# GpSimd takes over raw forms of the right operand and two quadrant sums per pair in the last aggregation

**Profiler page.** How to read it: one execution, slowest core, us unless ns; L and a number is a source line. 1 busy time by engine, 2 the same in 40 slices (tenths; PEclk the granted TensorE clock), 3 DMA queues, 4 the chain that set the end, 5 groups by cost and what they waited for, 6 DMA issues and landing times. The chain is left out here.

```text
span 576.2 us, 9553 instructions
## 1 busy us (share of the span) xinstructions
PE 568.8 (99%) x3092; PEld 494.7 (86%) x3092; DVE 390.1 (68%) x507; ACT 285.4 (50%) x861; POOL 53.9 (9%) x58
## 2 busy tenths in 40 slices
PE   8999999999999999999999999999999899999997
PEld 6887888888888888888888888888889899999997
DVE  6888647565565546975644435539599998779772
ACT  4577797677677673433232422135826333333330
POOL 0333411113113111000000000000000000000000
PEclk9999999999999999999999999999999999999999
DMA  7997989756757557799966766622225444442411
GB/s 231 243 204 150 245 248 292 201 163 217 198 164 219 145 180 185 191 231 242 221 200 175 208 188 196 192 73 73 74 91 165 125 150 130 147 146 79 144 38 36
DMA packets 79679, 97.94 MB, mean 170 GB/s; under 512 B 6176, under 2 KB 55328, under 8 KB 77344
## 3 DMA queue, kind: packets, MB, share of 16 engines
q1 hardware_dynamic: 77056, 92.95, 57.8%
q0 software_dynamic: 2304, 4.20, 4.3%
q10 hardware_dynamic: 288, 0.39, 0.2%
HBM read 76.55 MB, written 20.97 MB: 169 GB/s over the span
## 5 line engine op out<-in xcount | busy, mean ns | idle before, releaser
L407 PE MATMUL acc<-act_hi,blk_hi 128*128 128x512 f32 (+2 forms) x768 | 275.2, 358 | 0.5 <-DVE blk_lo L906 0.5
L409 PE MATMUL acc<-act_hi,blk_lo 128*128 128x512 f32 (+2 forms) x768 | 275.0, 358 | 0.0
L408 PE MATMUL acc<-act_lo,blk_hi 128*128 128x512 f32 (+2 forms) x768 | 275.0, 358 | 0.0
L906 DVE TENSOR_TENSOR blk_lo<-tr,blk_hi 128x1024 fp32r<-128x1024 f32 (+2 forms) x79 | 114.3, 1448 | 79.4 <-ACT blk_hi L726 60.3
L407 PEld LDWEIGHTS acc<-act_hi,blk_hi 128*128 128x128 f32 x768 | 145.1, 189 | 21.7 <-issue 0.7
L409 PEld LDWEIGHTS acc<-act_hi,blk_lo 128*128 128x128 f32 x768 | 145.1, 189 | 21.4
L408 PEld LDWEIGHTS acc<-act_lo,blk_hi 128*128 128x128 f32 x768 | 145.1, 189 | 21.2
L643 ACT ACTIVATE blk_hi<-tr 128x128 fp32r<-128x128 f32 x256 | 75.3, 296 | 39.2 <-issue 18.7
L726 ACT CAST blk_hi<-tr 128x1024 fp32r<-128x1024 f32 x32 | 33.7, 1052 | 111.6 <-PE acc L409 101.8
L817 ACT CAST blk_hi<-tr 128x1024 fp32r<-128x1024 f32 x29 | 30.3, 1051 | 46.3 <-PE acc L409 37.3
L643 ACT ACTIVATION_READ_ACCUMULATOR blk_hi<-tr 128x1 f32 x256 | 48.0, 187 | 0.0
(11 more groups left out here) (115 smaller groups left out, 584.1 us busy)
## 6 DMA issues: line engine op xcount, KB each, us to landing
tr<-adj_t_blocks SPq DMA_DIRECT2D x50, 512.0 KB, 4.5
nat<-in_adj_dram SPq DMA_DIRECT2D x64, 256.0 KB, 5.8
adj_t_blocks<-tr SPq DMA_DIRECT2D x16, 1024.0 KB, 3.9
nat<-in_adj_dram SPq DMA_DIRECT2D x128, 128.0 KB, 3.0
late<-adj_t_blocks SPq DMA_DIRECT2D x10, 512.0 KB, 5.1
res<-in_L_gnn_bias_dram POOLq DMA_DIRECT2D x16, 256.0 KB, 10.2
out_dram<-res SPq DMA_DIRECT2D x62, 64.0 KB, 3.0
res<-in_x_dram SPq DMA_DIRECT2D x8, 256.0 KB, 7.4
```

Source lines behind the costliest of these rows:

```text
L407: nc.tensor.matmul(dst, w[0], a[0], start=first, stop=False)
L408: nc.tensor.matmul(dst, w[0], a[1], start=False, stop=False)
L409: return nc.tensor.matmul(dst, w[1], a[0], start=False, stop=last)
L906: nc.vector.tensor_tensor(lo, raw, hi.bitcast(fp32), ALU.subtract).then_inc(s_blo, 1)
```

**Starting point.**

| | us |
|---|---|
| median of 3 runs | 578.68 |
| profiled execution, its own time | 578.03 |
| its span in the profile | 576.2 |
| TensorE (PE) busy | 568.8 (99% of the span) |
| VectorE (DVE) busy | 390.1 (68%) |
| ScalarE (ACT) busy | 285.4 (50%) |
| GpSimd (POOL) busy | 53.9 (9%) |
| stretch 440 to 480 us: TensorE, VectorE, ScalarE, GpSimd busy | 38.55, 36.48, 14.83, 0 |
| stretch 480 to 520 us: the same | 40.00, 33.64, 15.24, 0 |

**Task.**

```python
def layer0(x, adj, weight, bias):      # x: 2048 x 512, adj: 2048 x 2048, weight: 512 x 512, fp32
    h = relu(layernorm(x))
    return x + adj @ (h @ weight) + bias

def layer1(x, adj):
    h = relu(layernorm(x))
    a = (adj + adj.T) * 0.5 + eye(2048)
    deg = sum(a, axis=1)
    dinv = where(deg > 0, deg ** -0.5, 0)
    z = (dinv[:, None] * a * dinv[None, :]) @ h
    return x + adj @ z                 # this product is the last aggregation
```

**Patch.** GpSimd, idle in this stage before, runs a new function `late_raws`, which makes T1 to T4 of the second group; VectorE no longer does. It starts once the low half of the twelfth tile of z is there. T2 and T4 are made in two steps each, with `s_tpart` counting the first steps. Then, for the pairs 1 to 6, GpSimd makes the sums P1 and P3 (`pair_sum`), and VectorE keeps P2 and P4. For pair 0, VectorE still makes all four sums. The counter `s_praw` is replaced by one semaphore for each of P1 to P4.

```diff
@@ -223,9 +223,10 @@
         s_ch = sem("s_dve_chain")
         s_quad = {a: sem("s_" + a) for a in ("A11", "A12", "A21", "A22")}
         s_traw = sem("s_t_raw")
+        s_tpart = sem("s_t_part")
         s_thi = sem("s_t_hi")
         s_tlo = sem("s_t_lo")
-        s_praw = sem("s_p_raw")
+        s_p = {a: sem("s_" + a) for a in ("P1", "P2", "P3", "P4")}
         s_form = sem("s_form_done")
         s_m1 = sem("s_m1_copied")
         s_taken = sem("s_product_taken")
@@ -335,7 +336,7 @@
             wait_low(0, "N7")
             load_quad(1, "A21")
             wait_low(0, "M2")
-            sp.wait_ge(s_praw, 4)
+            sp.wait_ge(s_p["P4"], 1)
             load_quad(1, "A22")
             sp.wait_ge(s_tlo, 6)
             load_quad(1, "A11")
@@ -345,7 +346,7 @@
                 wait_low(q - 2, "N3")
                 load_quad(q, "A21")
                 wait_low(q - 1, "N6")
-                sp.wait_ge(s_praw, 4 * q)
+                sp.wait_ge(s_p["P4"], q)
                 load_quad(q, "A22")
                 store(2 * q - 1, s_taken, 7 * (q - 2) + 6)
                 wait_low(q - 1, "N7")
@@ -398,6 +399,41 @@
             with pool.Fori(0, NT // 2) as i:
                 add_cols(2 * i, 0)
                 add_cols(2 * i + 1, 1)
+
+            def late_raws():
+                u, l = z_tiles(1)
+                t1, t2, t3, t4 = (raw_form(name, 1) for name in ("T1", "T2", "T3", "T4"))
+                pool.wait_ge(s_traw, 4)
+                pool.wait_ge(s_alo, 2 * NT + H + G)
+                nc.gpsimd.tensor_tensor(t2, nxt[:, u, E:], nxt[:, u, 0:E], ALU.subtract).then_inc(s_tpart, 1)
+                nc.gpsimd.tensor_tensor(t1, nxt[:, u, 0:E], nxt[:, u, E:], ALU.subtract).then_inc(s_traw, 1)
+                pool.wait_ge(s_alo, 3 * NT)
+                pool.wait_ge(s_tpart, 1)
+                nc.gpsimd.tensor_tensor(t2, t2, nxt[:, l, E:], ALU.subtract).then_inc(s_traw, 1)
+                nc.gpsimd.tensor_tensor(t4, nxt[:, l, E:], t4, ALU.subtract).then_inc(s_tpart, 1)
+                pool.wait_ge(s_traw, 6)
+                pool.wait_ge(s_tpart, 2)
+                nc.gpsimd.tensor_tensor(t4, t4, t1, ALU.add).then_inc(s_traw, 1)
+                nc.gpsimd.tensor_tensor(t3, nxt[:, l, E:], nxt[:, u, E:], ALU.subtract).then_inc(s_traw, 1)
+
+            def pair_sum(q, name):
+                h = homes[q]
+                pool.wait_ge(s_quad["A21"], 16 * (q + 1))
+                if name == "P1":
+                    pool.wait_ge(s_quad["A22"], 16 * (q + 1))
+                    pool.wait_ge(s_p["P2"], q)
+                    pool.wait_ge(s_blo, SPLIT_Q + 7 * q - 2)
+                    a, b = h["A21"], h["A22"]
+                else:
+                    pool.wait_ge(s_quad["A11"], 16 * (q + 1))
+                    pool.wait_ge(s_p["P1"], q + 1)
+                    a, b = h["A11"], h["A21"]
+                nc.gpsimd.tensor_tensor(h[name], a, b, ALU.add).then_inc(s_p[name], 1)
+
+            late_raws()
+            for q in range(1, PAIRS):
+                pair_sum(q, "P1")
+                pair_sum(q, "P3")
 
 
         @block.tensor
@@ -809,7 +845,7 @@
                 if raw in s_quad:
                     act.wait_ge(s_quad[raw], 16 * (q + 1))
                 else:
-                    act.wait_ge(s_praw, 4 * q + int(raw[1]))
+                    act.wait_ge(s_p[raw], q + 1)
                 if f < S:
                     act.wait_ge(s_acc, TILE3 + 1 + f // 2)
                 else:
@@ -1162,33 +1198,32 @@
 
                 h = homes[q]
                 if name == "P1":
-                    dve.wait_ge(s_quad["A21"], 16 * (q + 1))
-                    dve.wait_ge(s_quad["A22"], 16 * (q + 1))
-                    if q > 0:
-                        dve.wait_ge(s_blo, SPLIT_Q + 7 * q - 2)
+                    dve.wait_ge(s_quad["A21"], 16)
+                    dve.wait_ge(s_quad["A22"], 16)
                     a, b = h["A21"], h["A22"]
                 if name == "P2":
                     dve.wait_ge(s_quad["A11"], 16 * (q + 1))
-                    dve.wait_ge(s_praw, 4 * q + 1)
+                    dve.wait_ge(s_p["P1"], q + 1)
                     if q == 0:
                         dve.wait_ge(s_acc, TILE3 + 1)
                     else:
                         dve.wait_ge(s_blo, SPLIT_Q + 7 * q - 1)
                     a, b = h["P1"], h["A11"]
                 if name == "P3":
-                    dve.wait_ge(s_praw, 4 * q + 2)
+                    dve.wait_ge(s_p["P2"], 1)
                     a, b = h["A11"], h["A21"]
                 if name == "P4":
                     dve.wait_ge(s_quad["A12"], 16 * (q + 1))
-                    dve.wait_ge(s_praw, 4 * q + 3)
+                    dve.wait_ge(s_p["P2"], q + 1)
+                    dve.wait_ge(s_p["P3"], q + 1)
                     dve.wait_ge(s_blo, SPLIT_Q + 7 * q + 1)
                     a, b = h["A12"], h["P2"]
-                nc.vector.tensor_tensor(h[name], a, b, ALU.add).then_inc(s_praw, 1)
+                nc.vector.tensor_tensor(h[name], a, b, ALU.add).then_inc(s_p[name], 1)
 
             def split_form(q, name):
                 f = 7 * q + FORMS.index(name)
                 if RAW[name] == "P2":
-                    dve.wait_ge(s_praw, 4 * q + 4)
+                    dve.wait_ge(s_p["P4"], q + 1)
                 split_block(SPLIT_Q + f, unit(blk_hi, f % S), unit(blk_lo, f % S), homes[q][RAW[name]])
 
             def done(q, name):
@@ -1238,9 +1273,6 @@
                 nc.vector.tensor_tensor(upper(q, 1), upper(q, 1), product_of(q, "N3"), ALU.add).then_inc(s_taken, 1)
 
             n += 4
-            first_raw(1)
-            second_raw(1, 5)
-            fourth_raw(1, 6)
             take_out(0, FIRST)
             split_t("T2", 1, 4)
             raw_p(0, "P1")
@@ -1249,7 +1281,6 @@
             raw_p(0, "P3")
             raw_p(0, "P4")
             split_form(0, "N6")
-            third_raw(1)
             take_out(1, FIRST + 1)
             split_t("T3", 1, 5)
             split_form(0, "N7")
@@ -1263,12 +1294,10 @@
             split_t("T4", 1, 8)
             split_form(0, "N3")
             take_n5(0)
-            raw_p(1, "P1")
             raw_p(1, "P2")
             take_c11(0)
             split_form(1, "M1")
             take_c21(0)
-            raw_p(1, "P3")
             raw_p(1, "P4")
             split_form(1, "N6")
             split_form(1, "N7")
@@ -1279,8 +1308,6 @@
                 more = q + 1 < PAIRS
                 split_form(q, "N5")
                 take_u2(q, n)
-                if more:
-                    raw_p(q + 1, "P1")
                 split_form(q, "N4")
                 take_u3(q, n)
                 split_form(q, "N3")
@@ -1289,7 +1316,6 @@
                 take_c11(q)
                 if more:
                     split_form(q + 1, "M1")
-                    raw_p(q + 1, "P3")
                 take_n5(q)
                 if more:
                     raw_p(q + 1, "P4")
```

**Estimate beforehand.** The prediction took TensorE to bound the last aggregation. VectorE, nought to 6.5 us later from blocking less removed work, would give TensorE 4 us of new waits, none recovered: 582.5 us, range 577.5 to 587.0.

**After the run.** Change in run time: +1.3%.

| | before | after |
|---|---|---|
| median, us | 578.48 (577.76 to 579.45, 4 runs) | 585.72 (584.31 to 587.36, 4 runs) |
| profiled execution: its own time and span, us | 578.03, 576.2 | 585.38, 583.6 |
| busy, us: TensorE, VectorE, ScalarE, GpSimd | 568.8, 390.1, 285.4, 53.9 | 572.1, 396.6, 285.6, 100.3 |
| VectorE instructions with a duration | 507 | 491 |

The change makes the kernel slower: ratio 1.0127, 95% interval 1.0114 to 1.0140, 7.2 us. VectorE has 16 instructions fewer and is nevertheless busy 6.5 us longer; that alone says that its other instructions became longer.

What follows compares the result with a forecast made beforehand.

Steps and rivals of the forecast that it cites:

- What can be won: Last aggregation, change from first pair to second: TensorE's waits for low halves; at most about 1.4 us, giving 577.2 us.
- The main cause: VectorE between 418 and 455 us: stands behind GpSimd adds while both read SBUF; 7.3 to 13.8 us of blocking.
- The price of GpSimd's add: GpSimd add of 1024 columns, priced by no row: bounds of 1.22 us (VectorE's time) and 2.3 us (eight selects).
- How late VectorE gets: Between 418 and 455 us: 7.3 to 13.8 us blocking against 7.3 us removed; nought to 6.5 us later, nearer upper end.
- New waits of TensorE: Last aggregation: VectorE's small lead used up, so 4 us of new waits, none recovered later because TensorE is full.
- its lead of 1.95 us at N6: First pair: N6's low half is done at 430.77 us, 1.95 us before its product starts at 432.72 us.
- the sum itself: Whole kernel: 4 us of new TensorE waits, none recovered, leading to 582.5 us; no term for the clock.
- Later pairs: Pairs after the early ones: VectorE has lead enough to hide two blocked sums each.

**Why the prediction was right in direction, and 3 us short.**

**What can be won.** The prediction said that TensorE bounds this stage and that VectorE costs it at most 1.4 us, 0.50 and 0.94 us of waits at the change from the first pair to the second. The trace of the kernel before shows no other wait of TensorE there. In the changed kernel both are gone, but just ahead of them TensorE stands for 2.49 us, in which VectorE catches up; that relieving VectorE wins the 1.4 us is not shown by any run.

**The main cause** of the 7.2 us, as predicted: VectorE and GpSimd exclude each other while VectorE's instruction reads two SBUF tensors and GpSimd adds from SBUF. With the kernel before left whole and GpSimd only adding at about the same places into a tile that nobody reads, the time rose to 586.2 us (one run) from 578.7, and VectorE's instructions with two SBUF inputs took about 2 us instead of 1.22. In the changed kernel an instruction of 0.69 us with two SBUF inputs lasts 2.44 us beside a GpSimd add, while the one before it, which reads PSUM, keeps 0.41 us. With only the pair sums moved to GpSimd, VectorE waited for nothing of GpSimd's ahead of TensorE's one wait, and the blocking alone, 3.85 us in two instructions, made TensorE wait 2.9 us; that kernel took 581.2 us. The Trainium skill, SBUF — State Buffer, section "Who interferes with whom", says that a VectorE instruction with two SBUF inputs contends with a GpSimd instruction that reads SBUF and that one with at most one does not, outside two-port modes, which it says `tensor_tensor` lacks; the traces agree, with 0.42 us to 1.59 us for the first kind and 0.42 us unchanged for the second.

The other explanation is that VectorE waits for results of GpSimd. As the changed kernel ran, this made up much of the first of TensorE's two new waits: VectorE began the low half of T2 (its subtraction that splits T2 for TensorE) 4.25 us later than before, because it stood until GpSimd had made T4, and was then blocked for 2.1 us. But with that wait cut to what it needs, the low half of T2 started 3.8 us earlier and the kernel still took 585.0 us instead of 585.7, because it and the two instructions behind it were blocked instead, 2.33, 3.41 and 3.25 us in place of 1.22. Ahead of the second wait VectorE waits for nothing of GpSimd's and is only blocked.

**The price of GpSimd's add** was given as 1.2 to 2.3 us. It is 2.40 us, twice VectorE's 1.22, just above the range. The Trainium skill, GPSIMD Engine Reference, section "3.1 Elementwise — side-by-side cycle accounting", has 4497 ns against 2293 ns for 2048 columns, 1.96 times; 2.40 against 1.22 us for 1024 columns is 1.97 times, so the trace agrees.

**How late VectorE gets** was put at nought to 6.5 us, nearer the upper end. The low half of N6, the second product of the first pair, came 6.5 us later, at the end of the range. That it fits is partly luck. The forecast was six adds of blocking less six instructions removed, but two of the six adds, the sums of pair 1, come only from 446.95 us on, long after N6; and of the 6.5 us 4.25 were idle time ahead of T2, which the forecast did not have.

**New waits of TensorE** were put at 4 us. The waits for VectorE went from 1.44 to 5.52 us, 4.1 us more. The size was right, the places were not: the forecast took VectorE's lateness less its lead of 1.95 us at N6, while TensorE waited 3.03 us one product earlier, at M1, and 2.49 us for the low half of T4, where the two sums of pair 1 blocked VectorE for 3.8 us; the two old waits went. With 4 us of waits as forecast, the sum still came out 3 us too small.

**The step that failed** is the sum itself: it took the price of a wait to be its length, and put the clock behind it at nothing. Behind the new waits of 3.03 and 2.49 us the granted clock was 0.50 for about 3 us each, and TensorE's steps took 0.21 us instead of 0.12. That cost 2.95 us, counted over 13 and 17 steps; behind the waits of before, 0.50 and 0.94 us, the clock stayed at 1.00. Waits of 4.1 us and 2.95 us of lower clock make 7.0 of the 7.4 us by which the spans differ. With only the pair sums moved to GpSimd, executions of one kernel bear this out: three with a mean granted clock of 0.996 or 0.997 took 581.22 to 581.75 us, two at 0.999 and 1.000 took 579.65 and 579.76.

**Later pairs** were said to have lead enough to hide two blocked sums each. So it was: from 460 to 560 us TensorE was busy without a gap, with VectorE at 35 us of 40. The loss by halves shows the same: the second group's raw forms alone on GpSimd cost 4.7 us, the sums alone 2.5 us, and the latter at the change to pair 1, where two of them stretched 0.69 and 1.22 us to 2.50 and 3.26; it was TensorE's only wait there.

**A dependency that was overlooked.** The prediction did not see that the low half of T2 still waited for T4, though the new T4 no longer reads T2. It stood idle for 6.38 us there, but without the needless part of the wait the time was only 0.7 us less, and the ranges of the runs overlap (584.61 to 585.44 us against 584.31 to 587.36).

**What to carry to other kernels.**

Work moved from VectorE to an idle GpSimd frees VectorE only if the two do not read SBUF at once: look at how many inputs of VectorE's neighbouring instructions lie in SBUF, and compare their durations with those of the kernel before, since blocked time shows up as busy time and not as a gap. Here each 1.22 us taken from VectorE became a GpSimd add of 2.40 us, and came back as up to 2.2 us of blocking. Move such work to stretches where VectorE has lead or reads PSUM (the sums of the later pairs cost nothing), and price a new wait of TensorE with what its clock loses behind it, not with its length alone.

**What the runs showed of the hardware that was not expected.**

Of the waits of TensorE that the change brought, the one of 2.49 us was followed by 0.50 of granted clock; with the wait for T2 cut, one of 2.37 us at the same place in the stage as the 3.03 us was followed by a clock of 1.00, with steps of 0.12 us, and the second there, 3.12 us, again by 0.50. So the price of a wait is not proportional to its length. And neither engine wins for good when both are ready: with that wait cut, VectorE's instructions (2.33, 3.41, 3.25 us) and GpSimd's adds (3.19, 3.38 us instead of 2.40) alternate, and both kinds are lengthened.
